# A decoder's first self attention: its output stores issued by SyncE in place of GpSimd

## The chip, the core and the metric

The kernel runs on one core of a Trainium2 chip. The metric is the device time of one execution in microseconds. Three runs of the kernel before gave 2744.99, 2748.57 and 2761.37; the median is 2748.57.

A core has five engines, each with its own stream of instructions that it works through in order: TensorE (PE in the profile; PEld are its weight loads), VectorE (DVE), ScalarE (ACT), GpSimd (POOL) and SyncE (SP), which does no arithmetic and issues transfers. They wait for each other on semaphores. A DMA is issued by SyncE, ScalarE or GpSimd and then carried out by 16 DMA engines. Rows marked SPq, ACTq or POOLq are the part of an engine that hands out transfers and computes registers.

## The reference, cut to what matters

The reference is a decoder of two layers on x of shape (4, 512, 512): self attention, cross attention and a mixture of experts, twice. The change touches the self attention of the first layer alone:

```
q = jnp.einsum('bsd,ed->bse', x, Wq).reshape(b, s, 32, 16).transpose(0, 2, 1, 3)
k = jnp.einsum('bsd,ed->bse', x, Wk).reshape(b, s, 8, 16).transpose(0, 2, 1, 3)
v = jnp.einsum('bsd,ed->bse', x, Wv).reshape(b, s, 8, 16).transpose(0, 2, 1, 3)
q, k = _apply_rope(q, k, s)
qg = q.reshape(b, 8, 4, s, 16)
scores = jnp.einsum('bkgqd,bkld->bkgql', qg, k) * SCALE
attn = jax.nn.softmax(scores, axis=-1)
out = jnp.einsum('bkgql,bkld->bkgqd', attn, v)
...
return jnp.einsum('bsd,ed->bse', out, Wo)
```

There are 32 query heads of 16 elements and 8 key heads; four query heads share a key head. No mask is used here.

## The kernel before

The kernel is a sequence of phases with a barrier of all engines between them. `paired_attention_phase` is the second: the phase before it wrote rotated queries and keys (`qT`, `kT`, each split into three parts for precision) and values to DRAM. The phase after it, the output projection, reads `attnT` (the weighted values, not yet divided) and `sums` (the softmax denominators).

The work is cut into 32 units, one for each pair of batch and key head. A unit is 4 heads x 512 queries x 512 keys. It passes through five stages in a software pipeline, each stage one step after the one before:

- stage 0: SyncE loads queries and keys into `q_st` and `k_st` (six DMAs, L929 and L930); GpSimd loads the values into `v` (L944).
- stage 1: TensorE forms the scores once (`pass_1`, L1027, 16 matmuls), VectorE takes each row's negated maximum (L1083).
- stage 2: the 16 columns of maxima are turned by TensorE (L1036), split by VectorE into `max_hi` and `max_lo` (L1073, L1075), and SyncE writes them as two more rows of `q_st` (four DMAs, L937), so that the second product subtracts the maximum by itself.
- stage 3: TensorE forms the scores again, keys by queries (`pass_2`, L1008, 8 pairs), ScalarE takes the exponential (L990), and TensorE begins the weighted sum with `v` (L1046). The ones beside the values in `v` give the softmax sums in the same product.
- stage 4: TensorE ends the weighted sum, ScalarE copies it to `o_sb` (L979, semaphore `o_copied`), and eight DMAs store it: for each of the four heads 16 rows to `attnT` (L961) and one row to `sums` (L963).

There are `NS = 4` buffers for what passes between the stages. `pipeline` (L67) writes out the first 8 steps, rolls the steps 8 to 31 into a hardware loop whose body is four steps, and writes out the last 4. Within the loop a DRAM address depends on the turn, so that registers must be computed for it. In step s of SyncE stand, in this order: a wait for `st_ready` (the last L1008 of the step before, which frees the buffer), the six loads of unit s, a wait for `max_ready`, the four DMAs of maxima for unit s - 2. GpSimd has in step s: a wait for `pv_done`, the value load of unit s, in steps 0 to 3 a side job (`run_side_job`, which splits a quarter of another input and stores it), a wait for `o_copied`, the eight stores of unit s - 4. ScalarE waits for `stored[p]`, four steps later, before it writes over `o_sb[p]`.

Of the kernel before, what the change touches and what calls it, by code (L numbers as in the profile page):

```python
# [66 lines left out]
def pipeline(e, n, depth, step, period=2):  # L67


    head = depth + period  # L70
    head += (n - head) % period
    assert n > head
    for s in range(head):
        step(Step(s, n, period))
    with e.Fori(0, (n - head) // period) as turn:
        for k in range(period):
            step(Step(head + k, n, period, turn))
    for s in range(n, n + depth):
        step(Step(s, n, period))
# [18 lines left out]
class Phase:  # L98
# [6 lines left out]
    def sb(self, name, shape, dt=F32):  # L105
        return self.ctx.enter_context(self.nc.sbuf_tensor(f"{self.name}_{name}", shape, dt))
# [4 lines left out]
    def sem(self, name):  # L111
        self.sems.append(self.nc.alloc_semaphore(name=f"{self.name}_{name}"))
        return self.sems[-1]
# [736 lines left out]
def paired_attention_phase(nc, name, qT, kT, v_dram, attnT, sums, ident_dram, side_job):  # L850
# [7 lines left out]
    HD, KVH, KC, NS = 16, 8, S // P, 4  # L858
    units, scale = B * KVH, HD ** -0.5
# [7 lines left out]
    with ph.ctx:  # L867
# [10 lines left out]
        o_sb = [sb(f"o_sb{p}", [P, S]) for p in range(NS)]  # L878
# [11 lines left out]
        stored = [sem(f"stored{p}") for p in range(NS)]  # L890
# [8 lines left out]
        o_copied = sem("o_copied")  # L899
# [3 lines left out]
        N_STORES = 8  # L903
# [3 lines left out]
        def rows_of(t, src, first, n):  # L907
            return src[bass.ds(t // KVH, 1), bass.ds(t % KVH * 4 * HD + first, n), :].rearrange("b r t -> (b r) t")

        @block.sync  # L910
        def _(sp):
            sp.dma_start(ident[:, :], ident_dram).then_inc(consts_in, 16)
            sp.wait_ge(ones_set, 1)
            for p in range(NS):
                for r in range(2):
                    sp.dma_start(k_st[p][64 * r + ROWS:64 * r + TOP, :].bitcast(F32), ones[0:2, :]).then_inc(ones_in, 16)

            def step(st):
                if st.live(0):
                    t, p = st.item(0), st.slot(0)  # L920
                    if st.reused(0):
                        sp.wait_ge(st_ready, NP * (t - NS) + NP)
                    batch, kv = bass.ds(t // KVH, 1), t % KVH
                    keys = kT[:, batch, bass.ds(kv * HD, HD), :].rearrange("n b d t -> n d (b t)")
                    for r in range(2):
                        for hp in range(2):
                            head = kv * 4 + 2 * hp + r
                            queries = qT[:, batch, bass.ds(head * HD, HD), :].rearrange("n b d t -> n d (b t)")
                            sp.dma_start(q_st[p][64 * r:64 * r + ROWS, hp, :].bitcast(F32), queries).then_inc(loaded[p], 16)  # L929
                        sp.dma_start(k_st[p][64 * r:64 * r + ROWS, :].bitcast(F32), keys).then_inc(loaded[p], 16)  # L930
                if st.live(2):
                    t, p = st.item(2), st.slot(2)
                    sp.wait_ge(max_ready, t + 1)
                    for r in range(2):
                        for n, src in enumerate((max_hi, max_lo)):
                            row = 64 * r + ROWS + n
                            sp.dma_start(q_st[p][row:row + 1, :, :].bitcast(F32).rearrange("o h (c t) -> o (h c) t", t=P),  # L937
                                         src[p][NP * r:NP * r + NP, :].bitcast(F32)).then_inc(max_in[p], 16)
            pipeline(sp, units, 4, step, NS)

        @block.gpsimd
        def _(pool):
            def load_values(t, p):
                pool.dma_start(v[p][:, :, 0:HD], v_dram[bass.ds(t // KVH * S, S), bass.ds(t % KVH * HD, HD)].rearrange("(c p) d -> p c d", p=P)).then_inc(v_in[p], 16)  # L944

            pool.memset(ones[:, :], 1.0).then_inc(ones_set, 1)
            for t in range(NS):
                load_values(t, t)

            def step(st):  # L950
                if st.live(0) and st.reused(0):
                    t, p = st.item(0), st.slot(0)
                    pool.wait_ge(pv_done, KC * (t - NS) + KC)
                    load_values(t, p)
                if st.turn is None and st.base < B:
                    run_side_job(pool, st.base)
                if st.live(4):
                    t, p = st.item(4), st.slot(4)
                    pool.wait_ge(o_copied, t + 1)
                    for h in range(4):  # L960
                        pool.dma_start(rows_of(t, attnT, h * HD, HD), o_sb[p][32 * h:32 * h + HD, :]).then_inc(stored[p], 16)  # L961
                        total = sums[bass.ds(t // KVH, 1), bass.ds(t % KVH * 4 + h, 1), :].rearrange("b r t -> (b r) t")
                        pool.dma_start(total, o_sb[p][32 * h + HD:32 * h + HD + 1, :]).then_inc(stored[p], 16)  # L963
            pipeline(pool, units, 4, step, NS)
            for p in range(NS):
                pool.wait_ge(stored[p], 16 * N_STORES * (units // NS))

        @block.scalar
        def _(act):
# [2389 lines left out]
def decoder(nc, x, ctx_rows, ctx_slices, ctx_chunks, ctx_mask, ident, lower8, lower16, causal,  # L3359
# [4 lines left out]
    def scratch(name, shape):  # L3364
# [14 lines left out]

    qkv_phase(nc, "qkv0", x, w_qkv0, cos0, sin0, ident, 8, qT, kT, v, q_order="hlh", k_order="hhl")  # L3380
    paired_attention_phase(nc, "attn0", qT, kT, v, attnT, sums, ident, context_split(ctx_rows, *ctx_split))
    out_proj_phase(nc, "proj0", attnT, w_out0, x, x1, False, False, xn_out=xn_split,
                   sums=sums, inverses=inverses, spread_dram=head_spread0)
# [109 lines left out]
```

## Time and profile before

| | us |
|---|---|
| median of three runs | 2748.57 |
| the profiled execution | 2745.59 |
| its span, first to last instruction | 2744.1 |
| TensorE busy in the span | 2211.4 (81%) |
| VectorE busy | 1735.8 (63%) |
| ScalarE busy | 1215.9 (44%) |
| GpSimd busy | 1227.9 (45%) |
| mean granted clock of TensorE, share of full speed | 0.897 |

Busy counts computing instructions (on GpSimd also the time in which it prepares a DMA); it does not count what SyncE does in handing out transfers. How long SyncE takes over a transfer is read from the timeline of its queue. The first self attention lies between about 133 and 577 us of the span. "Idle before, from" names the instruction whose end let a waiting one start.

### The profile page before, as it was taken

The numbers are of one execution on the slowest core, as the hardware profiler recorded it, in microseconds if no ns is written. First come the engines' busy times: TensorE is split into PE (matmuls) and PEld (weight loads), VectorE is DVE, ScalarE is ACT, GpSimd is POOL, SyncE is SP. The second block draws the span as 40 slices with busy tenths as digits, with TensorE's granted clock in tenths as the row PEclk, the third lists the DMA queues.
The fourth block names the chain that finished last, engine by engine and source line by source line (L and its number), as shares of the span: only waits on it lengthen the run. The fifth ranks groups of instructions, "written<-read, shape, count | busy, mean of one in ns | idle before, by whom it ended". The sixth has DMA issues, their size and how long they took to land. (4 is left out here: it accounts for less than half of the span.)

```text
span 2744.1 us, 40986 instructions
## 1 busy us (share of the span) xinstructions
PE 2211.4 (81%) x12020; PEld 1565.4 (57%) x12020; DVE 1735.8 (63%) x3127; ACT 1215.9 (44%) x1716; POOL 1227.9 (45%) x1090
## 2 busy tenths in 40 slices
PE   6668999957799739699997945599794959599989
PEld 5523333335466417588886835345373736488878
DVE  6558888827466474288885758566335665277755
ACT  2216767732333212278782223245431212288851
POOL 1235333332234345199984146222226133388862
PEclk9859999979899869899998977599997979799999
DMA  5552222127666451434335433434255142556555
GB/s 167 169 194 94 65 63 65 57 83 238 166 178 180 116 198 21 116 130 137 132 102 191 161 135 90 115 99 110 70 179 176 64 172 49 124 189 210 176 178 189
DMA packets 261449, 366.97 MB, mean 134 GB/s; under 512 B 61272, under 2 KB 142456, under 8 KB 257480
## 3 DMA queue, kind: packets, MB, share of 16 engines
q1 hardware_dynamic: 183656, 262.51, 30.8%
q0 software_dynamic: 35424, 81.93, 10.0%
q10 hardware_dynamic: 42240, 20.98, 2.5%
q8 instruction: 61, 1.00, 0.2%
q14 instruction: 68, 0.56, 0.1%
HBM read 360.70 MB, written 117.65 MB: 174 GB/s over the span
## 5 line engine op out<-in xcount | busy, mean ns | idle before, releaser
L1083 DVE TENSOR_REDUCE attn_neg_max<-attn_s_ps 128x1 f32<-128x512 f32 x512 | 323.3, 683 | 90.5 <-PE attn_s_ps L1027 90.0
L990 ACT ACTIVATE attn_probs<-attn_st_ps 128x1024 f32<-128x1024 f32 x256 | 254.4, 1024 | 152.4 <-PE attn_st_ps L1008 151.4
L1027 PE MATMUL attn_s_ps<-attn_k_st,attn_q_st 48*128 48x512 f32 x512 | 208.4, 488 | 53.8 <-DMA attn_k_st<-kT_parts 32.3
L1027 PEld LDWEIGHTS attn_s_ps<-attn_k_st,attn_q_st 48*128 48x128 f32 x512 | 92.7, 200 | 222.7 <-DVE attn_neg_max L1083 173.3
L3013 DVE TENSOR_TENSOR ffn0experts_up_lo<-ffn0experts_up_raw,ffn0experts_up_hi 128x1408 fp32r<-128x1408 f32 x78 | 185.0, 2372 | 40.7 <-ACT ffn0experts_up_hi L2909 40.7
L2902 POOL TENSOR_TENSOR ffn0experts_dn_lo<-ffn0experts_dn_raw,ffn0experts_dn_hi 128x1536 fp32r<-128x1536 f32 x39 | 182.4, 4676 | 28.0 <-ACT ffn0experts_dn_hi L2942 28.0
L1570 DVE CUSTOM_DVE_ANT_0 attn_masked<-attn_s_ps,attn_mask 128x512 f32<-128x512 f32 (+3 forms) x256 | 120.8, 490 | 80.8 <-PE attn_s_ps L1508 78.6
L3013 DVE TENSOR_TENSOR ffn1experts_up_lo<-ffn1experts_up_raw,ffn1experts_up_hi 128x1024 fp32r<-128x1024 f32 x94 | 141.0, 1500 | 45.4 <-ACT ffn1experts_up_hi L2909 45.4
L1008 PE MATMUL attn_st_ps<-attn_q_st,attn_k_st 50*128 50x512 f32 x512 | 161.8, 463 | 3.6 <-DMA attn_q_st<-attn_max_lo 2.6
L2902 POOL TENSOR_TENSOR ffn1experts_dn_lo<-ffn1experts_dn_raw,ffn1experts_dn_hi 128x1024 fp32r<-128x1024 f32 x47 | 133.2, 2835 | 54.6 <-ACT ffn1experts_dn_hi L2942 54.6
L1046 PE MATMUL attn_o_ps<-attn_probs,attn_v 128*32 128x512 f32 x1024 | 143.2, 633 | 0.3
L1478 ACT ACTIVATE attn_probs<-attn_st_ps 128x1024 f32<-128x1024 f32 (+3 forms) x128 | 89.7, 707 | 119.4 <-PE attn_st_ps L1495 118.6
L1450 POOL TENSOR_SCALAR_AFFINE_SELECT attn_probs<-attn_probs 128x256 f32<-128x256 f32 x128 | 52.0, 406 | 173.9 <-ACT attn_probs L1478 173.7
L2909 ACT ACTIVATE ffn0experts_up_hi<-ffn0experts_up_raw 128x1408 fp32r<-128x1408 f32 x78 | 107.5, 1378 | 36.7 <-DMA ffn0experts_up_raw<-in_w_up 36.7
L1279 PE MATMUL cross_o_ps<-cross_probs,cross_v 128*128 128x512 f32 x256 | 120.3, 592 | 0.0
L1508 PE MATMUL attn_s_ps<-attn_k_st,attn_q_st 96*128 96x512 f32 (+3 forms) x256 | 102.2, 409 | 19.8 <-DMA attn_v<-v 14.6
L2909 ACT ACTIVATE ffn1experts_up_hi<-ffn1experts_up_raw 128x1024 fp32r<-128x1024 f32 x94 | 99.3, 1056 | 41.2 <-DMA ffn1experts_up_raw<-in_w_up 41.2
L1324 DVE TENSOR_REDUCE cross_neg_max<-cross_s_ps 128x1 f32<-128x512 f32 x128 | 82.2, 678 | 47.0 <-PE cross_s_ps L1263 47.0
L1231 ACT ACTIVATE cross_probs<-cross_st_ps 128x1024 f32<-128x1024 f32 x64 | 65.5, 1024 | 100.2 <-PE cross_st_ps L1248 100.2
L445 POOL TENSOR_TENSOR qkv_q_cos<-qkv_qkv,qkv_cos 128x640 f32<-128x640 f32 x32 | 52.7, 1648 | 126.7 <-ACT qkv_qkv L391 117.5
L2896 POOL DMA_INDIRECT ffn0experts_x<-ffn_xn,ffn0experts_idx x39 | 80.8, 2072 | 53.9 <-DMA ffn0experts_idx<-ffn_token_of_slot 48.1
L1508 PEld LDWEIGHTS attn_s_ps<-attn_k_st,attn_q_st 96*128 96x128 f32 x256 | 52.3, 206 | 85.6 <-DVE attn_top L1570 53.7
(575 smaller groups left out, 6832.3 us busy)
## 6 DMA issues: line engine op xcount, KB each, us to landing
ffn0experts_up_raw<-in_w_up SPq DMA_DIRECT2D x39, 1408.0 KB
ffn1experts_up_raw<-in_w_up SPq DMA_DIRECT2D x47, 1024.0 KB
ffn0experts_dn_raw<-in_w_down SPq DMA_DIRECT2D x39, 768.0 KB
ffn1experts_dn_raw<-in_w_down SPq DMA_DIRECT2D x47, 512.0 KB
qT_parts<-qkv_qT_hi ACTq DMA_DIRECT2D x48, 256.0 KB
attn_q_st<-qT_parts SPq DMA_DIRECT2D x128, 96.0 KB
attn_q_st<-qT_parts SPq DMA_DIRECT2D x48, 256.0 KB, 3.6
ffn_y<-ffn1experts_y SPq DMA_DIRECT2D x47, 256.0 KB
```

Source lines behind the costliest of these rows:

```text
L990: act.activation(probs[g][:, :, :], st_ps[g % 2][:, :, :], ACT.Exp, scale=scale).then_inc(exp_ready, 1)
L1008: mm = pe.matmul(st_ps[g % 2][:, r, :], k_st[p][half, kc * P:(kc + 1) * P], q_st[p][half, hp, :], start=True, stop=True)
L1027: pe.matmul(s1_ps[BANK[g]][:, :], q_st[p][half, hp, qt * P:(qt + 1) * P], k_st[p][half, :], start=True, stop=True).then_inc(s1_ready, 1)
L1046: mm = pe.matmul(o_ps[32 * h:32 * h + 32, :], v[p][:, kc, :], probs[2 * kc + h // 2][:, h % 2, :], start=kc == 0, stop=kc == KC - 1)
L1083: dve.tensor_reduce(neg_max[p % 2][:, col:col + 1], s1_ps[BANK[g]][:, :], AX.X, ALU.max, negate=True).then_inc(s1_read, 1)
L1279: mm = pe.matmul(o_ps[:, :], v[p][:, kc, :], probs[2 * st.slot(stage, 2) + g][:, b, :], start=kc == 0, stop=kc == KC - 1)
L1478: act.activation(probs[g][:, :, q0:S], st_ps[g % 2][:, :, q0:S], ACT.Exp, scale=scale).then_inc(exp_ready, 1)
L1508: pe.matmul(s1_ps[at % 2][:, 0:keys], q_st[p][0:ROWS, h, qt * P:(qt + 1) * P], k_st[p][0:ROWS, 0:keys], start=True, stop=True).then_inc(s1 ...
L1570: dve.tensor_tensor_reduce(masked[k % 2][:, 0:keys], s1_ps[place(t, n) % 2][:, 0:keys], mask[:, S - keys:S], 1.0, 3.0 * NEG, ALU.add, ALU. ...
L2902: pool.tensor_tensor(dn_lo[p][:, :, :], dn_raw[p][:, :, :], dn_hi[p][:, :, :].bitcast(F32), ALU.subtract).then_inc(dn_lo_ready, 1)
L2909: act.activation(hi[:, chunks, :], raw[:, chunks, :], ACT.Copy).then_inc(up_hi_ready, 1)
L3013: dve.tensor_tensor(lo[:, chunks, :], raw[:, chunks, :], hi[:, chunks, :].bitcast(F32), ALU.subtract).then_inc(up_lo_ready, 1)
```

## The change

The eight stores of stage 4, with their wait for `o_copied`, are taken out of GpSimd's program and put at the end of a step in SyncE's. The final waits for `stored` go with them. Shapes, order among the stores, semaphores and buffers are the same.

```diff
@@ -936,7 +936,16 @@
                             row = 64 * r + ROWS + n
                             sp.dma_start(q_st[p][row:row + 1, :, :].bitcast(F32).rearrange("o h (c t) -> o (h c) t", t=P),
                                          src[p][NP * r:NP * r + NP, :].bitcast(F32)).then_inc(max_in[p], 16)
+                if st.live(4):
+                    t, p = st.item(4), st.slot(4)
+                    sp.wait_ge(o_copied, t + 1)
+                    for h in range(4):
+                        sp.dma_start(rows_of(t, attnT, h * HD, HD), o_sb[p][32 * h:32 * h + HD, :]).then_inc(stored[p], 16)
+                        total = sums[bass.ds(t // KVH, 1), bass.ds(t % KVH * 4 + h, 1), :].rearrange("b r t -> (b r) t")
+                        sp.dma_start(total, o_sb[p][32 * h + HD:32 * h + HD + 1, :]).then_inc(stored[p], 16)
             pipeline(sp, units, 4, step, NS)
+            for p in range(NS):
+                sp.wait_ge(stored[p], 16 * N_STORES * (units // NS))
 
         @block.gpsimd
         def _(pool):
@@ -954,16 +963,7 @@
                     load_values(t, p)
                 if st.turn is None and st.base < B:
                     run_side_job(pool, st.base)
-                if st.live(4):
-                    t, p = st.item(4), st.slot(4)
-                    pool.wait_ge(o_copied, t + 1)
-                    for h in range(4):
-                        pool.dma_start(rows_of(t, attnT, h * HD, HD), o_sb[p][32 * h:32 * h + HD, :]).then_inc(stored[p], 16)
-                        total = sums[bass.ds(t // KVH, 1), bass.ds(t % KVH * 4 + h, 1), :].rearrange("b r t -> (b r) t")
-                        pool.dma_start(total, o_sb[p][32 * h + HD:32 * h + HD + 1, :]).then_inc(stored[p], 16)
             pipeline(pool, units, 4, step, NS)
-            for p in range(NS):
-                pool.wait_ge(stored[p], 16 * N_STORES * (units // NS))
```

In the order of instructions this is seen on SyncE in the rolled loop, here the end of a step's maxima and the beginning of what follows (a row has the line, the instruction, and for a DMA what it writes and reads with the shape; ISA and REGISTER_ALU rows are register arithmetic):

```order
 L937 DMA attn_q_st<-attn_max_hi 1x8x128
 L937 DMA attn_q_st<-attn_max_lo 1x8x128
+L941 REGISTER_ALU
+L943 ISA x2
+L943 DMA attnT<-attn_o_sb 16x512
+L945 ISA
+L945 DMA sums<-attn_o_sb 1x512
+L943 ISA
+L943 DMA attnT<-attn_o_sb 16x512
+L945 ISA
+L945 DMA sums<-attn_o_sb 1x512
```

The last four rows come twice more, so eight stores with nine address instructions stand before the next step's loads (L929). They are lines 943 and 945 of the changed kernel, L961 and L963 of the one before.

On GpSimd in the rolled loop, one step before the change begins with the value load and goes on with the stores:

```order
L944 ISA x2
L944 DMA attn_v<-v 128x4x16
L959 REGISTER_ALU
L961 ISA x2
L961 DMA attnT<-attn_o_sb 16x512
L963 ISA
L963 DMA sums<-attn_o_sb 16x1x32
```

and with the change two whole steps are these rows:

```order
L953 ISA x2
L953 DMA attn_v<-v 128x4x16
L962 ISA
L953 ISA x2
L953 DMA attn_v<-v 128x4x16
```

Only the value load and its addresses are left. TensorE's, VectorE's and ScalarE's rows are the same in both kernels.

## Rows read from the trace of the kernel before

**Rows 1.** SyncE's queue in order of time: start, length, line, transfer, idle before.
```profile
249.71 1.83 SPq L929 DMA_DIRECT2D attn_q_st<-qT_parts  x2
...
395.04 1.89 SPq L929 DMA_DIRECT2D attn_q_st<-qT_parts  x2
397.22 0.74 SPq L930 DMA_DIRECT2D attn_k_st<-kT_parts  x1
398.26 1.77 SPq L929 DMA_DIRECT2D attn_q_st<-qT_parts  x2
...
400.97 0.71 SPq L937 DMA_DIRECT2D attn_q_st<-attn_max_hi  x1
...
403.11 0.62 SPq L937 DMA_DIRECT2D attn_q_st<-attn_max_lo  x1
407.04 1.88 SPq L929 DMA_DIRECT2D attn_q_st<-qT_parts  x2
...
529.29 1.87 SPq L929 DMA_DIRECT2D attn_q_st<-qT_parts  x2
```

**Rows 2.** Waits of SyncE's queue, 249 to 530 us: total, times, longest.
```profile
SPq L929 <- PE attn_st_ps L1008: 69.4, 24, 3.7
SPq L937 <- DVE attn_max_lo L1075: 0.7, 1, 0.7
```

**Rows 3.** Busy time by stretch: length, each engine's busy time, PEclk, DMA share, GB/s.
```profile
224.00:237.00 13.00, 10.85 (x65) 4.09 (x65) 10.07 (x18) 8.30 (x9) 10.40 (x20) 1.00 0.29 86
...
249.50:541.50 292.00, 266.60 (x1560) 99.82 (x1560) 252.91 (x434) 205.70 (x217) 112.39 (x216) 0.99 0.21 64
...
1620.00:1650.00 30.00, 16.67 (x82) 14.58 (x83) 25.17 (x44) 10.31 (x23) 22.56 (x13) 0.74 0.25 75
```

**Rows 4.** Waits of all engines, 249.5 to 541.5 us: the longest in total.
```profile
PEld attn_s_ps L1027 <- DVE attn_neg_max L1083: 137.1, 203, 1.6
```

**Rows 5.** The maxima's DMA of the second attention (L1432), time from issue to landing.
```profile
DMA to landing us min/median/max: 1.8/1.8/1.8
```

**Rows 6.** TensorE in order of time at the border of two steps.
```profile
405.87 0.72 PE L1008 MATMUL attn_st_ps<-attn_q_st,attn_k_st 50*128 50x512 f32 x2
...
407.67 0.50 PE L1008 MATMUL attn_st_ps<-attn_q_st,attn_k_st 50*128 50x512 f32 x2
```

**Rows 7.** GpSimd in order of time, two of one step's stores.
```profile
402.35 0.50 POOL L961 DMA_DIRECT2D attnT<-attn_o_sb  x1
403.02 0.49 POOL L963 DMA_DIRECT2D sums<-attn_o_sb  x1 [0.17 <-issue]
```

**Rows 8.** SyncE's stores elsewhere, by line: duration ns min/median/max.
```profile
L1424 SPq DMA_DIRECT2D attnT<-attn_o_sb x16: 356/368/368, 1798.1 to 1977.2; - x16
...
L1426 SPq DMA_DIRECT2D sums<-attn_sum_sb x64: 245/256/340, 1798.5 to 1978.5; - x64
...
L2486 SPq DMA_DIRECT2D ffn_plan<-ffn0route_plan_int x1: 253/253/253, 1066.0 to 1066.0; - x1
L2486 SPq DMA_DIRECT2D ffn_plan<-ffn1route_plan_int x1: 242/242/242, 2318.1 to 2318.1; - x1
```

**Rows 9.** SyncE's transfers of few rows within SBUF and within DRAM, by line.
```profile
L916 SPq DMA_DIRECT2D attn_k_st<-attn_ones x8: 563/563/792, 133.7 to 138.2; - x8
...
L2474 SPq DMA_DIRECT2D ffn_token_of_slot<-in_fill x2: 617/648/680, 970.9 to 2225.2; - x2
```

**Rows 10.** SyncE's queue in order of time, steps written out before the loop.
```profile
190.35 1.52 SPq L929 DMA_DIRECT2D attn_q_st<-qT_parts  x2
191.91 0.69 SPq L930 DMA_DIRECT2D attn_k_st<-kT_parts  x1
...
210.45 1.52 SPq L929 DMA_DIRECT2D attn_q_st<-qT_parts  x2
```

**Rows 11.** The phase's end: GpSimd's last store, SyncE's first transfer after it.
```profile
576.19 0.49 POOL L963 DMA_DIRECT2D sums<-attn_o_sb  x1
...
585.91 0.36 SPq L1696 DMA_DIRECT2D proj_sums_sb<-sums  x1
```

## The prediction

> **What bounds the kernel now.** I first placed the phase. In the timeline of SyncE's queue the rolled loop of the first self attention runs from 249.71 us, where its first step loads its first queries, to the step that begins at 529.29: 24 steps, and (529.29 - 249.71) / 23 = 12.16 us for one [rows 1]. The reader is to see there that a step's six loads and four row maxima stand back to back. From 395.04 to 403.11 + 0.62 = 403.73 SyncE does nothing but issue, 8.69 us; the next step's first load comes at 407.04.
>
> Then the waits of that queue. SyncE waits 69.4 us in 24 steps for TensorE's last score tile (L1008) and 0.7 us for the maxima [rows 2]. That is 69.4 / 24 = 2.89 us of idle time in a step of 12.16, so SyncE is occupied for 9.27 us: the 8.69 of issuing and some 0.6 around the wait. **2.89 us is all the room that there is for the moved stores**, since SyncE works strictly in order.
>
> TensorE and VectorE bound the loop now. In 292 us TensorE is busy 266.6 us at a granted clock of 0.99 and VectorE 252.9 [rows 3]; they mostly wait for each other, TensorE's weight loads 137.1 us for the row maxima [rows 4]. What SyncE delivers comes just in time. The last maxima are issued at 403.11; the same kind of transfer lands 1.8 us after issue in the second attention [rows 5], so by about 404.9. The matmuls that need them (the first L1008 of the next step) start at 407.67 [rows 6]. The slack is 407.67 - 404.91, about 2.7 us.
>
> GpSimd has time to spare: a store costs it 0.48 to 0.50 us, and 0.17 us of address arithmetic stands before most in the loop [rows 7]. Nobody behind it waits for these stores.
>
> **The change part by part.** It moves 8 stores of a step from GpSimd to SyncE, 256 in all: 24 loop steps, 4 written out before it and 4 after. Computation, buffers and bytes stay.
>
> *GpSimd loses 8 x (0.48 + 0.17) = 5.2 us a step.* Worth nothing: only its own value loads stand behind the stores.
>
> *SyncE gains 8 stores a step; two prices are missing from the trace.*
>
> First, the issue. Nearest are SyncE's own stores from SBUF to DRAM in the second attention: 368 ns for 128 x 512 and 256 ns for 2 x 512; a store of one partition with 80 elements took 253 and 242 [rows 8]. I take 0.368 for the 16 x 512 rows of `attnT` and 0.256 for the 1 x 512 `sums`: 4 x 0.368 + 4 x 0.256 = 2.50 us. For the low end I take 0.245 for every store, 1.96 us. The high end comes from transfers of few rows that are no stores from SBUF to DRAM: 2 x 512 within SBUF took 563 ns, 16 x 384 within DRAM 648 [rows 9]; 4 x 0.563 + 4 x 0.648 = 4.84 us. I stay near the low end because direction and kind agree there.
>
> On few-row transfers the trace thus shows 256 ns for two partitions against 368 for 128. The Trainium skill, DMA: Bandwidth & Descriptors, section on why a DMA increments its semaphore by 16, says that a transfer spread over fewer than 16 engines makes the issuing sequencer write the missing increments itself. If that were dear on the 1 x 512 stores, their price would be that of the 563 ns row, and the sum below would rise by 4 x 0.307 = 1.2 us a step, some 28 us in all; the 256 ns row speaks against it.
>
> Second, the addresses. In the loop a destination that depends on the turn needs register instructions ahead of each store: one for each, two for the first. Between SyncE's loads these cost 397.22 - 396.93 = 0.29 us and 398.26 - 397.96 = 0.30 us [rows 1]; in the steps written out the gap is 191.91 - 191.87 = 0.04 [rows 10]. GpSimd's figure for it is 0.17 [rows 7], the low end. I take SyncE's: 8 x 0.29 = 2.32 us, and 0.1 for the first store's second address and loop arithmetic.
>
> Together 2.50 + 2.42 = 4.9 us a step against 2.89 us of room: **2.0 us too much, so SyncE becomes the bound of the loop at about 14.2 us a step.**
>
> *What is queued behind.* SyncE meets the wait for `o_copied` only after the maxima of the same step; the copy (L979) follows TensorE's weighted sum early in the step, so that wait costs nothing. Behind the stores are the next step's loads and then its maxima, and for these TensorE waits. One step's delay goes into the 2.7 us of slack; after that TensorE stands still 2.0 us each step before the first L1008. With stores of loop form between maxima there are 23 intervals: 23 x 2.0 - 2.7 = +43 us. The last stores of the loop are followed by a step without loads, where SyncE catches up.
>
> *The written-out steps* have no address arithmetic. There 8 stores cost about 2.5 + 8 x 0.04 = 2.8 us, which is within the room: nothing. They are in a stretch of heavy DMA traffic from the side job, for which I allow 2 us either way.
>
> *The end.* The last stores are issued by GpSimd until 576.68, and the next phase's first transfer follows at 585.91 [rows 11]. SyncE issues eight in 2.8 us where GpSimd needs 8 x 0.48 = 3.8: -1 us.
>
> Sum: +43 - 1 = +42 us on the profiled execution's 2745.59, 2787.6. The median shown, 2748.57, is 3.0 above that execution, so the forecast is **2791 us**.
>
> **The rivals.** Below, +-1% (27 us) is what I call no change, about what a measurement of this kernel can tell.
>
> *Room enough (no slower).* The mechanism is SyncE's idle 2.89 us taking up the stores. It decides at 2.89 us for eight, or 0.36 each with the address. For it: the two-row stores at 0.256, if the addresses were computed while the queue is still handing out the previous transfer. Fully hidden, only -1 us is left: 2748. Against it: SyncE shows 0.29 between its own loads, so the gap is not hidden there. Half way, at the shortest durations, 4 x 0.356 + 4 x 0.245 = 2.40, and GpSimd's 0.17, the stores take 3.8 us: 0.9 too much, 23 x 0.9 - 3.7 = +17, 2765. I give this family, -1 to +27, 24%.
>
> The Trainium skill, same page, section Issuing engines are not separate DMA queues, has it that the choice of the issuing engine saves only the sequencer's time, "usually small relative to the DMA itself". By that rule the time stays 2748. The rows of this trace tell against the word small: issuing fills 9.27 of SyncE's 12.16 us.
>
> *Dear stores (slower than forecast).* Both at their high ends: 4.84 + 2.4 = 7.2 us, 4.35 too much, 23 x 4.35 - 3.7 = +96, 2845. With one of the two dear: 4 x 0.648 + 4 x 0.256 + 2.4 = 6.0, 3.1 too much, +68, 2817. For it: the load of 48 rows and the maxima of this phase cost SyncE 0.62 to 0.74 each [rows 1], dearer than anything in the second attention. Against it: those write to SBUF. 22% for +56 and above.
>
> *The clock falls as well.* TensorE would be busy some 11 of 14.2 us, 77%, with a pause of 2 us in each step. In 224 to 237 us it was busy 10.85 of 13 (83%) at 1.00; at 1620 to 1650, busy 56%, the clock averaged 0.74, that is it fell from 2.4 to 1.2 GHz for part of the time [rows 3]. A step at 0.50 took 210.45 - 190.35 = 20.1 us [rows 10]. Five such steps above 14.2 would add 30 us: about 2821. The busy shares between are not in the trace. 3%.
>
> *Faster.* GpSimd's relief brings the value loads forward, yet nobody waits for them. 3%, for what I overlook.
>
> **How the numbers follow.** The forecast's own band is an excess of 1.4 to 2.6 us a step, +28 to +56, with 48%. Faster by over 1%: 3%. Within 1%: 24%. Slower by over 1%: 48 + 22 + 3 = 73%. The range takes in the half-hidden case at its cheap side, +5, and nearly all of the dear one: 2754 to 2842. Left out are the fully hidden case and gains, some 10%, and the far end of the dear case with the clock, some 8%.
>
> **What would show it.** SyncE's queue in the loop: L943 near 0.37 us and L945 near 0.26, about 0.29 between them, steps about 14.2 apart, and its wait for L1008 gone in the loop. TensorE: idle before the first L1008 of a step, released by the DMA of `attn_max_lo`, near 2 us x 22. If L945 is near 0.56, the few-row price was wrong; if the gaps are near 0.1, the address price. If SyncE still waits for L1008 in each step, the forecast falls with its central step. If the loop's steps are longer than SyncE's issuing explains, look at the granted clock.

## The result and the profile after

The changed kernel took **2790.02 us** (median of four runs, 2785.79 to 2809.59) against 2748.2 for the kernel before (four runs, 2744.99 to 2761.37). The ratio is 1.0157, 95% interval 1.0099 to 1.0215: slower, by between 1.0 and 2.2%. The forecast was 2791 with a range of 2754 to 2842.

The page of the changed kernel, first lines: the span, then each engine's busy time with its share.

```profile
span 2787.9 us, 40978 instructions
PE 2244.4 (81%) x12020; PEld 1575.0 (56%) x12020; DVE 1747.8 (63%) x3127; ACT 1216.9 (44%) x1716; POOL 1103.2 (40%) x834
```

GpSimd is busy 125 us less, and the kernel takes 43.8 us more in the span. Busy time thus says nothing of where the loss is. The timeline of SyncE's queue does, read at the same step borders as in [rows 1]: start, length, line, transfer.

```profile
250.83 1.88 SPq L929 DMA_DIRECT2D attn_q_st<-qT_parts  x2
...
558.98 1.85 SPq L929 DMA_DIRECT2D attn_q_st<-qT_parts  x2
...
564.00 0.73 SPq L930 DMA_DIRECT2D attn_k_st<-kT_parts  x1
...
566.91 0.62 SPq L937 DMA_DIRECT2D attn_q_st<-attn_max_lo  x1
567.93 0.35 SPq L943 DMA_DIRECT2D attnT<-attn_o_sb  x1
568.55 0.23 SPq L945 DMA_DIRECT2D sums<-attn_o_sb  x1
...
571.83 0.23 SPq L945 DMA_DIRECT2D sums<-attn_o_sb  x1
572.62 1.88 SPq L929 DMA_DIRECT2D attn_q_st<-qT_parts  x2
```

From 558.98 to 572.62 the queue goes from loads to maxima to stores to the next loads: 13.64 us. The last maxima end at 566.91 + 0.62 = 567.53, the last store at 571.83 + 0.23 = 572.06, so the stores with their addresses take 4.53 us. Between two stores there is a gap: 567.93 + 0.35 to 568.55 is 0.27 us. SyncE's queue waits from 250 to 573 us (total, times, longest):

```profile
SPq L929 <- PE attn_st_ps L1008: 9.1, 3, 5.4
```

The longest of the three, 5.4 us, ends at 250.83, where the loop's first load is issued; within the loop there are two, 3.7 us together. Before it was 69.4 us in 24 waits [rows 2]. **The room has been used up, and SyncE sets the pace.** The 23 intervals from the loop's first step to its last take 572.62 - 250.83 = 321.79 us against 279.58 before: 42.2 of the 43.8 us.

The chain of effects on TensorE, in the waits of all engines from 267 to 573 us (who waits, for whom: total, times, longest):

```profile
PEld attn_s_ps L1027 <- issue: 31.0, 15, 3.2
...
PE attn_s_ps L1027 <- DMA attn_k_st<-kT_parts: 20.2, 11, 2.8
```

and in TensorE's timeline at the border of the step shown above (in brackets the idle time and what ended it):

```profile
568.01 0.40 PE L1027 MATMUL attn_s_ps<-attn_k_st,attn_q_st 48*128 48x512 f32 x1
570.81 0.49 PE L1027 MATMUL attn_s_ps<-attn_k_st,attn_q_st 48*128 48x512 f32 x1 [2.41 <-DMA attn_k_st<-kT_parts]
571.54 0.64 PE L1008 MATMUL attn_st_ps<-attn_q_st,attn_k_st 50*128 50x512 f32 x2 [0.23 <-DMA attn_q_st<-attn_max_lo]
```

TensorE stands still before the first L1027 of a new unit, for the keys and queries that SyncE has issued late. The weight load at 570.81 has 2.84 us of idle time before it, which the view puts under "issue": the 31.0 us are, there at least, the same pause as the weight loads have it, and are not added to the 20.2. After the pause TensorE waits only 0.23 us for the maxima. The last key load is issued at 564.00 and TensorE goes on at 570.81, 6.8 us later. Before, that load was issued at 400.13 and the same product ran at 407.13, released by VectorE:

```profile
400.13 0.73 SPq L930 DMA_DIRECT2D attn_k_st<-kT_parts  x1
...
407.13 0.49 PE L1027 MATMUL attn_s_ps<-attn_k_st,attn_q_st 48*128 48x512 f32 x1 [0.54 <-DVE attn_neg_max L1083]
```

With the same 6.8 us the keys would have been there at 406.9, 0.2 us ahead of need; that is an estimate, as the view has no landing time for these loads. It would mean that the kernel was this tight before.

Last, the stretches (length, busy time of PE, PEld, DVE, ACT, POOL, then granted clock, DMA share, GB/s):

```profile
231.10:250.83 19.73, 17.65 (x66) 6.28 (x66) 11.23 (x20) 8.99 (x10) 0.75 (x1) 0.57 0.15 45
250.83:267.18 16.35, 15.92 (x65) 6.03 (x65) 10.35 (x19) 8.57 (x10) 0.75 (x1) 0.58 0.16 49
250.83:572.62 321.79, 285.23 (x1503) 107.14 (x1507) 243.88 (x416) 197.92 (x209) 17.24 (x23) 0.88 0.18 56
545.32:558.98 13.66, 13.03 (x67) 4.90 (x65) 10.59 (x18) 8.57 (x9) 0.75 (x1) 0.78 0.18 57
558.98:572.62 13.64, 10.52 (x65) 4.08 (x65) 9.90 (x17) 7.87 (x9) 0.75 (x1) 0.97 0.19 57
```

The clock in the loop is 0.88 of 2.4 GHz, 0.99 before [rows 3]. The last two rows are the reading to take along: at 0.78 TensorE needs 13.03 us for what it does in 10.52 at 0.97, and the step is not longer, as SyncE needs 13.6 anyway. Of the rows of single steps in the loop only the second, at 0.58 (mostly 1.2 GHz), has TensorE busy for longer than SyncE needs, 15.92 us. The first row, the step before the loop, is such a step too.

### The profile page after: what moved, and what is told of

Its sections match the earlier page's. It is cut to its first block and busy times, and to the rows that moved or that the text cites. A ratio compares the mean times of both kernels' runs of the same rounds, so it can differ in the third digit from the quotient of the medians.

```text
span 2787.9 us, 40978 instructions
## 1 busy us (share of the span) xinstructions
PE 2244.4 (81%) x12020; PEld 1575.0 (56%) x12020; DVE 1747.8 (63%) x3127; ACT 1216.9 (44%) x1716; POOL 1103.2 (40%) x834
## 5 line engine op out<-in xcount | busy, mean ns | idle before, releaser
L1027 PE MATMUL attn_s_ps<-attn_k_st,attn_q_st 48*128 48x512 f32 x512 | 227.4, 531 | 67.3 <-DMA attn_k_st<-kT_parts 53.4
L1027 PEld LDWEIGHTS attn_s_ps<-attn_k_st,attn_q_st 48*128 48x128 f32 x512 | 103.0, 222 | 248.5 <-DVE attn_neg_max L1083 158.7
L1008 PE MATMUL attn_st_ps<-attn_q_st,attn_k_st 50*128 50x512 f32 x512 | 180.8, 511 | 4.3 <-DMA attn_q_st<-attn_max_lo 3.6
L1046 PE MATMUL attn_o_ps<-attn_probs,attn_v 128*32 128x512 f32 x1024 | 160.6, 703 | 0.3
L953 POOL DMA_DIRECT2D attn_v<-v x32 | 24.3, 760 | 343.1 <-PE attn_o_ps L1046 322.7
L1508 PE MATMUL attn_s_ps<-attn_k_st,attn_q_st 96*128 96x512 f32 (+3 forms) x256 | 102.4, 410 | 19.3 <-DMA attn_v<-v 14.2
```

The source lines that it names most:

```text
L1008: mm = pe.matmul(st_ps[g % 2][:, r, :], k_st[p][half, kc * P:(kc + 1) * P], q_st[p][half, hp, :], start=True, stop=True)
L1027: pe.matmul(s1_ps[BANK[g]][:, :], q_st[p][half, hp, qt * P:(qt + 1) * P], k_st[p][half, :], start=True, stop=True).then_inc(s1_ready, 1)
L1046: mm = pe.matmul(o_ps[32 * h:32 * h + 32, :], v[p][:, kc, :], probs[2 * kc + h // 2][:, h % 2, :], start=kc == 0, stop=kc == KC - 1)
L1508: pe.matmul(s1_ps[at % 2][:, 0:keys], q_st[p][0:ROWS, h, qt * P:(qt + 1) * P], k_st[p][0:ROWS, 0:keys], start=True, stop=True).then_inc(s1 ...
```

## The experiments

The main theory: SyncE has 2.89 us to spare in a step, and whatever it issues beyond that lengthens each step by the same amount. Rivals: (A) the wait for `o_copied` holds SyncE up, (B) the stores' transfers on SyncE's queue delay the loads behind them, however quickly they are issued, (C) the lower clock makes the loss. Ratios are against the kernel before, with 95% intervals.

### Half of the stores

The four 16-row stores go to SyncE, the four `sums` stores stay on GpSimd with a semaphore of their own.

```diff
+                    sp.wait_ge(o_copied, t + 1)
+                    for h in range(4):
+                        sp.dma_start(rows_of(t, attnT, h * HD, HD), o_sb[p][32 * h:32 * h + HD, :]).then_inc(stored[p], 16)
...
-                        pool.dma_start(rows_of(t, attnT, h * HD, HD), o_sb[p][32 * h:32 * h + HD, :]).then_inc(stored[p], 16)
...
-                        pool.dma_start(total, o_sb[p][32 * h + HD:32 * h + HD + 1, :]).then_inc(stored[p], 16)
+                        pool.dma_start(total, o_sb[p][32 * h + HD:32 * h + HD + 1, :]).then_inc(pool_stored[p], 16)
```

> The 16-row stores of attnT on SyncE, the one-row stores of sums back on GpSimd. Theory (SyncE's issuing time): the trace of the changed kernel has SyncE occupied for about 13.8 us a loop step (9.3 without stores, 4.5 for eight). Four stores at 0.32 + 0.29 us and 0.1 for the first make 2.5, so 11.8 us, inside the step of 12.16: ratio to before 0.998 to 1.004. Rival A (the wait for o_copied stands in SyncE's way): the wait is still there, so the full loss, ratio about 1.015. Rival B (the stores' bytes on SyncE's queue delay the loads): 94% of the bytes are still there, ratio 1.012 or more.

Measured: 1.0004 (0.9977 to 1.0032), 2743.43 us. Waits of SyncE's queue from 250 to 540 us (the loads' line is L930 here):

```profile
SPq L930 <- PE attn_st_ps L1016: 7.8, 14, 1.7
```

SyncE still waits, 7.8 us in place of 69.4, and the steps stay near 12.0. Four stores fit into the room and cost nothing; the wait for `o_copied` is in this kernel too, and so are 128 of the 136 KB that a step stores.

### Eight added stores that wait for nothing

The real stores stay on GpSimd. SyncE issues eight more of the same shapes from a constant tile to scratch, with addresses that depend on the turn.

```diff
+                if st.live(4):
+                    t, p = st.item(4), st.slot(4)
+                    for h in range(4):
+                        sp.dma_start(rows_of(t, spare, h * HD, HD), ones[32 * h:32 * h + HD, :]).then_inc(spared[p], 16)
+                        total = spare_sums[bass.ds(t // KVH, 1), bass.ds(t % KVH * 4 + h, 1), :].rearrange("b r t -> (b r) t")
+                        sp.dma_start(total, ones[32 * h + HD:32 * h + HD + 1, :]).then_inc(spared[p], 16)
```

> The kernel before, whose real stores stay on GpSimd, with eight more stores in each SyncE step, at the place of the change and of the same shapes, from the constant ones to a scratch tensor that nobody reads, with addresses that depend on the turn, and without a wait for o_copied. Theory (issuing time): SyncE needs 13.7 us a step as in the changed kernel: 2785 to 2795, ratio 1.013 to 1.018. Rival A (the wait for o_copied): no such wait, ratio 1.000. Rival B (bytes on SyncE's queue): as the changed kernel, 1.015 too; the next run tells it from the theory.

Measured: 1.0192 (1.0153 to 1.0231), 2794.86 us, a little above the 1.013 to 1.018 expected. Loop steps take 13.6 to 14.3 us, but for two of 17.71 and 16.37 at granted clocks of 0.50 and 0.58. **Rival A falls**: no `o_copied` is waited for on SyncE, and the loss is there.

### The same stores with constant addresses

In the loop each added store writes to a fixed place, so that no register is computed; one wait for the transfers four steps back is added.

```diff
+                    t = t if st.turn is None else st.base - 4
+                    if st.reused(4):
+                        sp.wait_ge(spared[p], 16 * N_STORES * (st.uses(4) - 1))
```

> As the run with eight extra stores, but in the rolled loop each store has a constant address, so the bytes and the number of transfers on SyncE's queue are the same and the address arithmetic is gone (one wait for the transfers of four steps ago is added to keep writes apart). Theory (issuing time, half of it address arithmetic): 9.3 + 4 x 0.32 + 4 x 0.27 + 8 x 0.04 + 0.1 = 12.1 us a step, at the border: ratio 1.000 to 1.004. Rival B (bytes on the queue): as with turn-dependent addresses, about 1.015.

Measured: 1.0059 (1.0033 to 1.0085), 2760.69 us; 1.000 to 1.004 was expected. SyncE's queue in one step:

```profile
493.57 0.44 SPq L946 DMA_DIRECT2D spare<-attn_ones  x1
494.06 0.28 SPq L948 DMA_DIRECT2D spare_sums<-attn_ones  x1
494.37 0.31 SPq L946 DMA_DIRECT2D spare<-attn_ones  x1
```

The stores follow one another at 0.03 to 0.05 us. Most steps take 12.0 to 12.4 us; four take 15.5 to 16.3 at a granted clock of 0.67 to 0.69, where the others run at 1.00. The 23 intervals take 296.60 us, 17.0 more than before, and the four slow steps account for nearly all of it: some 14 us. **Rival B falls**: as many transfers and bytes, a third of the loss, and most steps as short as before. The address arithmetic decides: without it the eight just about fit. What is left is time that the clock took, in a queue with almost no room.

### Twelve stores, six stores

The changed kernel with four more 16-row stores to scratch:

```diff
+                    for h in range(4):
+                        sp.dma_start(rows_of(t, spare, h * HD, HD), ones[32 * h:32 * h + HD, :]).then_inc(spared[p], 16)
```

> The changed kernel with four more 16-row stores a step on SyncE, from the constant ones to a scratch tensor. Theory: SyncE needs 13.8 + 4 x (0.32 + 0.29) = 16.2 us a loop step, all of it on the path now: 23 x 2.45 = +56 us on the changed kernel, 2846, ratio 1.036 (1.032 to 1.042). If the changed kernel's loss were a wait for something other than SyncE's issuing, four stores more would add less than half of that.

Measured: 1.0287 (1.0253 to 1.0321), 2820.85 us, below the expectation. The four took

```profile
484.56 1.70 SPq L948 DMA_DIRECT2D spare<-attn_ones  x4
```

1.70 us, where 2.45 had been counted. Steps are 15.5 to 15.9 us long, some 1.8 more than with eight. A step grows by what the queue is really busy. The miss was in the address arithmetic: these four go to the same offsets as the step's `attnT` stores, and the program computes no register for them. FUSED_REGOPS rows are that arithmetic:

```profile
L944 SPq FUSED_REGOPS  x120: 47/108/183, 261.9 to 623.3; - x120
L948 SPq DMA_DIRECT2D spare<-attn_ones x128: 315/368/643, 204.5 to 659.9; - x128
```

L944, the `attnT` stores, has 120 of them; L948, the added stores, has none. Each of these takes 0.368 us (median) and the gaps are about 0.1 us, in place of 0.32 and 0.29.

And with three heads' stores on SyncE and the fourth's on GpSimd:

```diff
+                    for h in range(3):
+                        sp.dma_start(rows_of(t, attnT, h * HD, HD), o_sb[p][32 * h:32 * h + HD, :]).then_inc(stored[p], 16)
...
+                        sp.dma_start(total, o_sb[p][32 * h + HD:32 * h + HD + 1, :]).then_inc(stored[p], 16)
...
-                    for h in range(4):
+                    h = 3
```

> The stores of three heads on SyncE (six), those of the fourth on GpSimd. Theory: 9.3 + 3 x (0.61 + 0.52) + 0.1 = 12.8 us a step against 12.16: 23 x 0.6 = +14 us, and some more for the clock: ratio 1.005 to 1.009. A threshold in bytes or in the number of transfers would not put it between the run with four (1.000) and the one with eight (1.016).

Measured: 1.0073 (1.0041 to 1.0106), 2762.44 us, as expected; steps 12.5 to 13.3 us, but for three at 15.0 to 17.4 and clocks of 0.52 to 0.66. Of the 24.8 us that the loop of this profile lost, those three make some 10.

### The clock

The changed kernel a second time, and with six products of 128 x 128 without use on TensorE ahead of each unit's wait for its loads, to fill its pause:

```diff
+                if g == 0 and st.live(3):
+                    if not st.first(1):
+                        pe.wait_ge(s1_read, G1 * (t - 1) + 15)
+                    for _ in range(FILL):
+                        pe.matmul(s1_ps[BANK[0]][:, 0:P], ident[:, :], ident[:, :], start=True, stop=True)
```

> The changed kernel once more, as the mark for the next run on the same chip: ratio 1.0157 as measured before (1.013 to 1.020).

> The changed kernel with six matmuls of the identity (128 x 128) on TensorE at the border of two steps, ahead of its wait for the loads, into a score bank that the next product overwrites. They fill about 1.3 us of the pause. Theory (SyncE's 13.65 to 14.0 us a step are the bound, and the clock's falls beside it cost 5 to 8 us, where a step at half clock is longer than that): the falls become rarer, 2780 to 2786, 0.002 to 0.003 below the run before. Rival C (the clock, not SyncE, makes the loss): with the clock near 1.0 in the loop the time goes back to within 10 us of the kernel before. Rival D (the clock costs nothing): no difference, or longer by what the matmuls take.

Measured: 1.0144 (1.0106 to 1.0181), 2780.41 us, and with the products 1.0134 (1.0100 to 1.0168), 2777.11 us. The stretch from 250 to 540 us, of the first, then of the second:

```profile
250.00:540.00 290.00, 263.06 (x1308) 98.13 (x1306) 212.44 (x364) 172.30 (x181) 14.96 (x20) 0.81 0.17 54
```

```profile
250.00:540.00 290.00, 264.89 (x1635) 115.50 (x1633) 224.42 (x383) 181.95 (x192) 15.70 (x21) 1.00 0.18 56
```

At full clock the 23 intervals still take 318.35 us, 13.84 each, and the loss stays. **Rival C falls** as the cause of the loss with eight stores. The intervals do not tell the two runs apart: what the clock adds to the median is small. Profile against profile it is 321.79 - 318.35 = 3.4 us for the first profile of the changed kernel and 11.0 for the repeated one, which had four steps of 15.7 to 18.0 us at clocks of 0.50 to 0.58 and 329.31 us in the loop.

### Fewer, larger stores

If the number of stores is what costs, one store of the four sums (rows 16, 48, 80 and 112 of the buffer) in place of four should nearly fit.

```diff
-                        total = sums[bass.ds(t // KVH, 1), bass.ds(t % KVH * 4 + h, 1), :].rearrange("b r t -> (b r) t")
-                        sp.dma_start(total, o_sb[p][32 * h + HD:32 * h + HD + 1, :]).then_inc(stored[p], 16)
+                    total = sums[bass.ds(t // KVH, 1), bass.ds(t % KVH * 4, 4), :].rearrange("b r t -> (b r) t")
+                    sp.dma_start(total, o_sb[p][HD:P:32, :]).then_inc(stored[p], 16)
```

> The changed kernel with its four one-row stores of sums as one store of four rows: five stores on SyncE, the same bytes, all outputs stored. Theory: 9.3 + 4 x 0.61 + 0.6 = 12.3 us a step: 23 x 0.15 = +3, with the clock up to +12: ratio 1.001 to 1.005. If the bytes on SyncE's queue counted, 1.015.

Measured: 1.0093 (1.0066 to 1.0120), 2765.9 us, dearer than the 1.001 to 1.005 expected. The store's duration in ns, min/median/max:

```profile
L945 SPq DMA_DIRECT2D sums<-attn_o_sb x32: 528/638/653, 202.4 to 604.6; - x32
```

Four rows take 0.638 us to issue, one row 0.232, sixteen rows 0.318 (the lines of the changed kernel):

```profile
L943 SPq DMA_DIRECT2D attnT<-attn_o_sb x128: 314/318/1097, 200.1 to 620.6; - x128
...
L945 SPq DMA_DIRECT2D sums<-attn_o_sb x128: 232/233/1076, 200.6 to 620.9; - x128
```

A usual step takes 12.5 to 13.1 us where 12.3 was expected: the merged store saved three gaps and 4 x 0.232 - 0.638 = 0.3 us of issuing, but 0.638 is twice what had been counted for it. The rest of the miss is four steps of 14.2 to 16.5 us at clocks of 0.50 to 0.68. The Trainium skill, DMA: Bandwidth & Descriptors, section on why a DMA increments its semaphore by 16, says that for a transfer which uses fewer than 16 engines the issuing sequencer writes the missing increments itself. The 0.638 us of four rows against 0.318 of sixteen agrees with that being dear; the 0.233 us of one contiguous row is no counterexample, since the page has it that such a row can be split into sixteen parts. The two-row stores at 0.256 us [rows 8] do not fit and stay unexplained. The four rows also lie 32 partitions apart in the buffer; no run separates that from their number.

### Stores from ScalarE's queue

The eight stores are issued by ScalarE, two ahead of each of a step's last four exponentials.

```diff
+                    if g > COPY_AT and st.live(4):
+                        store(st, g - COPY_AT - 1)
```

> The eight stores issued by ScalarE, two after each of the last four exponentials of a step, GpSimd and SyncE without them. Theory (the engine's own time decides, room against price): ScalarE works 8.57 us of a 12.16 us step, so it has 3.6 us of room, and eight stores in the loop took SyncE 4.5: 13.1 us or more a step, +23 to +35 us, ratio 1.008 to 1.013. Rival (only SyncE's loads made the change dear; ScalarE's queue is free of them): ratio 1.000.

> The kernel with ScalarE's queue issuing the eight stores, two after each of the last four exponentials, once more, since its first ratio of 0.997 (0.9945 to 0.9995) went against what was expected. If ScalarE hands out transfers while its arithmetic part works on an exponential, the stores are free and the loop is as before: 0.997 to 1.001.

Measured: 0.9970 (0.9945 to 0.9995), 2739.52 us, and again 0.9975 (0.9952 to 0.9998), 2733.6 us. The first expectation, a loss, was wrong. ScalarE in order of time (ACTq is its queue):

```profile
402.32 1.03 ACT L991 ACTIVATE attn_probs<-attn_st_ps 128x1024 f32<-128x1024 f32 x1
402.71 0.33 ACTq L976 DMA_DIRECT2D attnT<-attn_o_sb  x1
403.27 0.24 ACTq L978 DMA_DIRECT2D sums<-attn_o_sb  x1
403.69 1.02 ACT L991 ACTIVATE attn_probs<-attn_st_ps 128x1024 f32<-128x1024 f32 x1 [0.34 <-issue]
```

The queue issues two stores while the exponential of 1.03 us runs; only 0.34 us is lost. The loop keeps its 12.0 us. The Trainium skill, Perfetto Trace Analysis, section Sequencer Loop, has the sequencer push an engine's instruction into a queue and go on to the next; these rows agree. Where this version's small gain comes from is told below, under the end of the phase.

All eight in one bunch behind the copy:

```diff
-                    if g > COPY_AT and st.live(4):
-                        store(st, g - COPY_AT - 1)
+                    if g == COPY_AT + 1 and st.live(4):
+                        for h in range(4):
+                            store(st, h)
```

> The same, with all eight stores in one bunch after the fourth exponential of a step. Theory (issuing overlaps only the instruction in work, 1.02 us here): the bunch takes 4.5 us, ScalarE's arithmetic stands still for about 3.4 of them, and TensorE waits for its exponentials: most of 24 x 2 to 3 us, ratio 1.010 to 1.025. Rival (ScalarE's queue is free of charge wherever the stores stand): ratio as the run before, 0.997 to 1.001.

Measured: 1.0594 (1.0547 to 1.0642), 2901.79 us, dearer than expected.

```profile
413.20 1.02 ACT L992 ACTIVATE attn_probs<-attn_st_ps 128x1024 f32<-128x1024 f32 x1 [0.44 <-PE attn_st_ps L1012]
...
417.19 0.24 ACTq L978 DMA_DIRECT2D sums<-attn_o_sb  x1
417.62 3.02 ACT L992 ACTIVATE attn_probs<-attn_st_ps 128x1024 f32<-128x1024 f32 x3 [3.39 <-PE attn_st_ps L1012]
```

The row at 417.62 puts the wait down to L1012, but the queue's last store ended at 417.43, just before: it was the issuing. One exponential covers about 1 us of some 4 us of issuing. The next ones start 3.39 us late, TensorE runs out of probabilities, and steps take 15 to 19.5 us at a clock of 0.65, two of them in a row:

```profile
440.91:456.13 15.22, 11.86 (x66) 4.29 (x66) 10.75 (x20) 8.55 (x10) 0.75 (x1) 0.92 0.16 51
456.13:475.51 19.38, 18.15 (x66) 6.37 (x66) 10.64 (x19) 8.69 (x10) 0.76 (x1) 0.50 0.13 40
```

At 0.92 the bunch costs 3.1 us a step, near the 2 to 3 expected; it is the fall to 1.2 GHz, which the expectation left out, that makes 7.2 of it.

### Cheaper loads in the first steps

The four-row store suggested that the 48-row loads, 0.73 us each, are dear for the same reason. In steps 0 to 3 each became three of 16 rows:

```diff
+            def load(st, dst, src, done):
+                if st.turn is None and st.base < SPLIT:
+                    for n in range(3):
+                        sp.dma_start(dst[n * HD:n * HD + HD, :], src[n]).then_inc(done, 16)
```

> The kernel before, stores on GpSimd, with each of the six loads of 48 rows in steps 0 to 3 issued as three loads of 16 rows. Theory: a 48-row transfer is slow to issue (0.69 us) and to land (TensorE's first product starts at 150.4, 7.2 us after unit 0's last load was issued, and it waits 5.7 us more for unit 1), a 16-row one as quick as a store of 16 rows (0.32): unit 0 is there about 2 us sooner and the second wait goes, together 5 to 8 us: ratio 0.997 to 0.998. Rival: these loads land late because of the side job's traffic and the first phase's, not for their shape: ratio 1.000, or above by the twelve more issues of each step.

Measured: 1.0016 (0.9991 to 1.0042), 2751.04 us; a small gain was expected. TensorE's first products of units 0 and 1:

```profile
148.56 1.19 PE L1035 MATMUL attn_s_ps<-attn_k_st,attn_q_st 48*128 48x512 f32 x3 [23.00 <-DMA attn_k_st<-kT_parts]
...
165.02 1.22 PE L1035 MATMUL attn_s_ps<-attn_k_st,attn_q_st 48*128 48x512 f32 x3 [6.58 <-DMA attn_k_st<-kT_parts]
```

The first unit starts 1.85 us sooner than before (150.41), the second 1.0, but the loop begins at 252.47 in place of 249.71. Three loads of 16 rows take longer to issue than one of 48, 1.34 us (the keys issued at 145.72 in that kernel) against 0.69 [rows 10]. So the loads did not become cheaper to issue, and the gain at the first unit is lost again before the loop. What these steps wait for stays open.

### All doses together

| stores of a step on SyncE | ratio | usual step, us | 23 intervals, us |
|---|---|---|---|
| none [rows 1] | 1 | 12.0 to 12.4 | 279.58 |
| 4 of 16 rows | 1.0004 | 12.0 | 279.22 |
| 6 | 1.0073 | 12.5 to 13.1 | 304.35 |
| 4 of 16 rows, 1 of 4 rows | 1.0093 | 12.5 to 13.1 | 307.89 |
| 8 | 1.0157, 1.0144 | 13.6 to 14.1 | 321.79, 329.31 |
| 8, with products that hold the clock | 1.0134 | 13.6 to 14.1 | 318.35 |
| 12 | 1.0287 | 15.5 to 15.9 | 358.24 |

Nothing below the room, and above it the usual step grows by the excess: this is what a queue with 2.89 us of idle time does. With the six stores and with the five, single steps at a low clock add about as much again, 10 to 14 us of a profile's loop. They hardly occur with no store or four (one of 13.51, one of 14.61 us) and none occurs where the products hold the clock.

## Why the prediction was right, and where not

*The mechanism held.* SyncE became the bound of the loop, its wait for L1008 is gone, and GpSimd's relief helped nobody. That `o_copied` costs nothing was confirmed by the added stores without that wait. The written-out steps gave nothing that shows: the loop begins 1.1 us later (250.83 against 249.71).

*The store block was over-counted.* The prediction had 0.368 and 0.256 us for the issues and 0.29 for each gap, 4.9 us in all. Measured: 0.318, 0.233, gaps mostly of 0.25 to 0.27, 4.53 us in all. The step is 13.84 us at full clock in place of 14.2.

*The slack was mis-sized, and at the wrong transfer.* The prediction took a landing of the maxima 1.8 us after issue from another phase, and so 2.7 us of slack. In the changed kernel the last maxima are issued at 566.91 and release L1008 at 571.54, 4.6 us later; by that figure, an estimate again, they would have come at 407.7 before, for a product that began at 407.67. The kernel before in fact shows TensorE waiting for them now and then (249.5 to 541.5 us):

```profile
PE attn_st_ps L1008 <- DMA attn_q_st<-attn_max_lo: 1.0, 4, 0.3
```

The loads of keys and queries, the last of them issued 2.9 us before the last maxima, need 6.8 us to where TensorE goes on; by the same estimate they had 0.2 us of slack, and they are needed first. So the pause is before L1027 and ended by `attn_k_st`, not before L1008 and ended by `attn_max_lo`, as the prediction wanted to see it. The deduction of 2.7 us did not come.

*The clock was called a rival of 3%, and it happened in part.* It fell to 0.88 in the loop, but most of it lies under SyncE's own time. It left 3.4 us in the loop of this profile, and 11.0 in the loop of the repeated one.

*The end was mis-sized.* From the loop's last step to the next phase's first transfer it took 50.66 us (572.62 to 623.28) against 56.62 (529.29 to 585.91): -6.0, where -1 was counted for faster issuing. The time lies behind the last store:

```profile
620.93 0.28 SPq L945 DMA_DIRECT2D sums<-attn_o_sb  x1
623.28 0.37 SPq L1696 DMA_DIRECT2D proj_sums_sb<-sums  x1
```

From its end, 621.21, to the next phase it is 2.1 us; with GpSimd as the issuer it was 585.91 - 576.68 = 9.2 [rows 11], 6.7 in the kernel that left the four sums there, and 4.2 in the one that left two stores there:

```profile
594.35 0.48 POOL L973 DMA_DIRECT2D sums<-attn_o_sb  x1
599.07 0.36 SPq L1707 DMA_DIRECT2D proj_sums_sb<-sums  x1
```

The ScalarE version shows 2.1 as well:

```profile
574.67 0.30 ACTq L978 DMA_DIRECT2D sums<-attn_o_sb  x1
577.04 0.36 SPq L1699 DMA_DIRECT2D proj_sums_sb<-sums  x1
```

Those 7 us are 0.26% of 2745, and its ratios are 0.9970 and 0.9975: most likely the place of its gain. So the wait behind GpSimd's last store grew with the number of its stores (with two, SyncE's own last store ends 0.8 us after it, at 595.61); why it does was not taken apart.

*The sum.* Profile against profile: +1.1 before the loop, +42.2 in it, -6.0 at the end, and +6.4 in all that follows (2787.9 - 623.28 = 2164.6 against 2158.2). Together +43.8, near the +42 of the forecast. But the loop's part is made of an excess of 1.69 a step, 23 x 1.69 = 38.8 (the prediction: 23 x 2.0 = 46), no deduction for slack, and 3.4 for the clock. The 6.4 us after the phase lie where nothing was changed; they stay open. The agreement of the totals to 1 us is therefore in part luck.

*The rule on issuing engines.* In the loop's timeline, 8 stores cost SyncE 4.53 us a step and the kernel 1.5%, while ScalarE issued the same 8 at no cost. The Trainium skill, DMA: Bandwidth & Descriptors, section Issuing engines are not separate DMA queues, says that another issuing engine saves only the sequencer's time, "usually small relative to the DMA itself". That only the sequencer's time is at stake agrees with these runs; that it is small does not, in a queue that was occupied for 9.27 of 12.16 us.

## What to carry to other kernels

Before moving transfers to another engine, read that engine's idle time in one step, and count each transfer with its issue, its address arithmetic in a rolled loop and the gap; below the idle time it is free, above it every step pays the excess. Near the border read the clock of each step too: a few slow steps can cost as much as the excess. Ask for each transfer behind the moved ones how long it takes from issue to its user, the slowest first: slack that looks like microseconds at one transfer may be tenths at another. Where an engine runs instructions of 1 us, its queue can issue a store or two beneath each at almost no cost, but not eight at once.

## What the runs showed of the hardware

- Issuing a store on SyncE took 0.233 us for one row of 512, 0.318 for sixteen, but 0.638 for four.
- Address arithmetic in a rolled loop put mostly 0.25 to 0.27 us before each store on SyncE, against 0.03 to 0.05 with fixed addresses, and about 0.1 where a store used registers that were computed already.
- ScalarE's queue issued two stores while an exponential of 1.03 us ran.
- After the last store of a phase the next phase began 2.1 us later when SyncE or ScalarE had issued the stores. After GpSimd's last store it was 4.2 us with two stores of a step on GpSimd, 6.7 with four and 9.2 with eight.
- A granted clock of 0.78 in a step cost nothing where the step was set by SyncE; at 0.50 to 0.59 steps of the changed kernel took 14.5 to 18.0 us in place of 13.6 to 14.1.
